# A two-layer attention kernel: one place where TensorE waits for its loads, and one piece of sends per weight group

### Which function is being tuned?

```python
def dice(x, alpha):
    p = sigmoid(x)
    return p * x + (1.0 - p) * alpha * x

def din_attention(target, seq, length, p):          # seq [2048, 200, 16]
    t = broadcast_to(target[:, None, :], seq.shape)
    inp = concatenate([t, seq, t - seq, t * seq], axis=-1)
    h = dice(inp @ p['aW1'] + p['ab1'], p['aal1'])  # 64 -> 16
    h = dice(h @ p['aW2'] + p['ab2'], p['aal2'])    # 16 -> 8
    score = (h @ p['aW3'] + p['ab3'])[..., 0]
    score = where(arange(200)[None, :] < length[:, None], score, 0.0)
    return einsum('bl,bld->bd', score, seq)

pool1 = din_attention(target1_emb, seq1_emb, seq1_len, p)
pool2 = din_attention(target2_emb, seq2_emb, seq2_len, p)
emb = concatenate([user_emb, pool1, target1_emb, pool2, target2_emb], axis=1)
return mlp(emb, p)                                  # 80 -> 32 -> 16 -> 1
```

### What does the change do?

The wait for a slot's tokens, weights and biases, which stood in the slot before, between layer 1 and the score, now stands in the slot itself, after the crossed part of layer 2 and ahead of layer 1. SP sends all eight weight transfers and then all four bias transfers of a group in one iteration out of three, behind one wait for layer 2; before, it sent half of each, then in its next iteration (after that iteration's waits, masks and tokens) the other half.

```diff
-                group, half = s // TW + 1, s % TW
-                if 2 <= group and group * TW < NT and half < 2:
-                    if half == 0:
-                        sp.wait_ge(x2_done, s)
-                    spread_weights(group, half)
-                    load_biases(group, half)
+                group = s // TW + 1
+                if s % TW == 0 and 2 <= group and group * TW < NT:
+                    sp.wait_ge(x2_done, s)
+                    for half in range(2):
+                        spread_weights(group, half)
+                    for half in range(2):
+                        load_biases(group, half)
...
-            def wait_for_loads(s, turn=None):
+            def loads(s, turn):
+
                 tokens = count(16 * (s // RX + 1), turn, 16)
                 spread = count(16 * NG * loads_of_weights(s // TW), turn, 16 * NG) if s % TW == 0 else None
                 biases = count(loads_of_biases(s // TC), turn, 64) if s % TC == 0 else None
-                first_wait(turn)
+                return tokens, spread, biases
+
+            def wait_for_loads(s, turn=None):
+                tokens, spread, biases = loads(s, turn)
                 pe.wait_ge(x_in[s % RX], tokens)
...
                 if s < NT:
                     evacuated = count(2 * s, turn, 12)
+                    loads(s, turn)
                     first_wait(turn)
+                    wait_for_loads(s, turn)
                     if s < TW:
-                        wait_for_loads(s)
                         pe.wait_ge(first_w, s + 1)
...
                     layer1_wide(s, 1)
-                    if TW <= s + 1 < NT:
-                        wait_for_loads(s + 1, turn)
...
                     if turn is not None and s + 1 < TW + TURN:
 
                         count(2 * s, turn, 12), count(2 * s + 2, turn, 12), count(s + 1, turn, 6)
+                        loads(s + 1, turn)
```

### Where does the old version spend its time?

How to read it: one execution, slowest core, us unless ns; L and a number is a source line. 1 busy time by engine, 2 the same in 40 slices (tenths; PEclk the granted TensorE clock), 3 DMA queues, 4 the chain that set the end, 5 groups by cost and what they waited for, 6 DMA issues and landing times.

```text
span 405.4 us, 21261 instructions
## 1 busy us (share of the span) xinstructions
PE 330.1 (81%) x9058; PEld 213.8 (53%) x9058; DVE 250.3 (62%) x1250; ACT 173.3 (43%) x279; POOL 179.3 (44%) x205
## 2 busy tenths in 40 slices
PE   4671496789689799798799979979879979989964
PEld 3440254456366466465456645646556646656642
DVE  5861254467477567586657756737666757767762
ACT  1442053445355255455535535535435555555521
POOL 2606046255255545635655546535553562342420
PEclk9997589999899899999989999989999999999995
DMA  6539926747667767777857777766686786784000
GB/s 176 186 64 300 299 51 195 212 143 228 177 166 214 223 207 225 224 209 210 225 172 219 226 213 198 208 203 198 202 222 187 236 244 180 233 254 135 6 2 1
DMA packets 51409, 75.76 MB, mean 187 GB/s; under 512 B 36384, under 2 KB 38832, under 8 KB 51376
## 3 DMA queue, kind: packets, MB, share of 16 engines
q1 hardware_dynamic: 50512, 74.92, 63.7%
q10 hardware_dynamic: 864, 0.47, 0.6%
HBM read 67.12 MB, written 2.24 MB: 171 GB/s over the span
## 4 chain that ended last, share of the span: by engine, by line
PE 43%; SPq 21%; DMA 15%; DVE 9%; issue 8%; POOL 2%; ACT 0%; ACTq 0%; DVEq 0%; POOLq 0%
SPq L266 13%; PE x L743 8%; PE sc L779 8%; DMA cb<-bias_parts 7%; PE x L717 7%; DMA W<-Wc 6%; DVE junk L586 6%; PE x L764 5%; PE x L734 4%; PE sc L773 4%; SPq L256 3%; SPq L250 2%; POOL Hm L664 2%; PE x L710 2%; PE x L727 2%
## 5 line engine op out<-in xcount | busy, mean ns | idle before, releaser
L664 POOL TENSOR_TENSOR Hm<-H,M 128x800 f32<-128x800 f32 x64 | 110.2, 1722 | 195.0 <-issue 89.0
L586 DVE CUSTOM_DVE_ANT_0 junk<-sc,X 128x200 f32<-128x200 f32 x512 | 151.6, 362 | 61.2 <-PE sc L779 61.2
L401 ACT ACTIVATE G<-x 128x800 f32<-128x800 f32 x128 | 107.3, 838 | 169.4 <-PE x L717 163.1
L578 DVE SCALAR_TENSOR_TENSOR H<-x,ratio,G 128x400 f32<-128x400 f32 x128 | 75.2, 629 | 79.8 <-ACT G L411 79.8
L743 PE MATMUL x<-X,W 64*32 64x200 f32 x2048 | 82.7, 358 | 9.8 <-issue 6.3
L743 PEld LDWEIGHTS x<-X,W 64*32 64x32 f32 x2048 | 46.0, 143 | 54.7 <-issue 51.4
L411 ACT ACTIVATE G<-x 128x400 f32<-128x400 f32 x128 | 57.5, 501 | 34.3 <-PE x L764 34.3
L717 PE MATMUL x<-X,W 64*32 64x200 f32 x2048 | 66.3, 354 | 1.2 <-issue 1.2
L764 PE MATMUL x<-G,BD 64*32 64x400 f32 x1024 | 63.9, 503 | 1.7 <-issue 1.7
L779 PE MATMUL sc<-Hm,W3s 32*64 32x400 f32 x1024 | 57.7, 515 | 0.0
L773 PE MATMUL sc<-M,b3s 32*64 32x400 bf16 x512 | 24.3, 355 | 40.8 <-DMA cb<-bias_parts 14.3
(11 more groups left out here) (97 smaller groups left out, 139.1 us busy)
## 6 DMA issues: line engine op xcount, KB each, us to landing
X<-in_tokens_t SPq DMA_DIRECT2D x64, 800.0 KB, 5.7
M<-mask_rows SPq DMA_DIRECT2D x32, 400.0 KB, 4.5
W<-Wc SPq DMA_DIRECT2D x160, 36.0 KB
mask_rows<-Mc SPq DMA_DIRECT2D x2, 700.0 KB
cb<-bias_parts SPq DMA_DIRECT2D x42, 4.5 KB
cb<-bias_parts SPq DMA_DIRECT2D x40, 9.0 KB
bias_parts<-C3a SPq DMA_DIRECT2D x2, 192.0 KB, 3.1
big<-in_cbig ACTq DMA_DIRECT2D x1, 333.5 KB, 4.0
```

The source lines that it names most:

```text
L401: nc.scalar.activation(G1[:, s % 2, a].rearrange("p (n m) -> p n m", n=2), x1[:, :, 0:W2C], ACT.Silu).then_inc(silu1_done, 1)
L578: nc.vector.scalar_tensor_tensor(out=H2[:, t % 2, half], in0=x2[:, b, 0:W2C], scalar=ratio[:, A_2:A_2 + 1], in1=G2[:, t % 2, half], op0=AL ...
L586: last = nc.vector.tensor_tensor_reduce(out=junk[:, u], in0=sc[:, 2 * c + a, b * L:b * L + L], in1=X[:, t % RX, u * L:u * L + L], scale=1. ...
L664: nc.gpsimd.tensor_tensor(Hm[:, t % 2], H2[:, t % 2], M2[:, t // TM % RM, t % TM], ALU.mult).then_inc(hm_done, 1)
```

### How fast was the old version?

| what | before |
|---|---|
| median of three runs | 404.42 us (402.31 to 408.6) |
| the profiled execution, its span | 407.22 us, 405.4 us |
| TensorE (PE) busy | 330.1 us, 81% |
| VectorE (DVE) busy | 250.3 us, 62% |
| GpSimd (POOL) busy | 179.3 us, 44% |
| ScalarE (ACT) busy | 173.3 us, 43% |
| chain that ended last | PE 43%, SP's queue 21%, DMA 15%, DVE 9%, issue 8% |
| its largest line | SP L266 (sends of weights) 13% |
| SP's queue, waits for pooling before a token load | 68.7 us, 28 times |
| token load, issue to landing | 5.7 us, median of 64 |
| DMA engines busy by the main queue | 63.7% |

### What happened to the run time?

Faster: a run takes 10.4% less time than it did.

The changed kernel takes 360.97 us, the median of four runs (359.96 to 361.94), against 403.37 us before (401.18 to 408.6, four runs): a ratio of 0.8965, 95% interval 0.891 to 0.902. Every ratio here is taken over the fast executions of both kernels, timed in the same session, in which the kernel before had medians of 403.4 to 406.7 us.

What follows compares the result with a forecast made beforehand. TensorE was taken to set the pace at 4.69 us a slot, held once in three slots by waits; 404.4 less 34 us (26, 6 and 2) gave 370 us. It predicted 371 us, range 363 to 384 us.

Steps and rivals of the forecast that it cites:

- the waits between layer 1 and the score are one wait for loads: TensorE between layer 1 and the score: three releasers are one wait for the next group's weights and biases, 29.9 us.
- The step that counted both edits into one margin: Per group's loads: landing at 13.8 us after the slot's start, need at 14.7, so the wait should nearly vanish.
- of the 29.9 us some 26 go: TensorE's waits between layer 1 and the score, over 288 us: some 26 of 29.9 us were to go.
- a tight margin of 0.9 us: From a group's last landing, at 13.8 us of its slot, to TensorE's need at 14.7 us: 0.9 us.
- the groups before 104 us give perhaps 6 more: Groups before 104 us, which have longer waits: perhaps 6 us more gain.
- matmuls that run slow after a wait give about 2: TensorE's matmuls that run slow after a wait: about 2 us of gain.
- The sum: Whole kernel: gains of some 26, perhaps 6 and about 2 us, 34 us off 404.4, giving 370 us.
- The strongest rival: Sends delay tokens, transfers land 2.5 us later, 20 groups wait about 2 us: near 406 us; chance 0.05 within 2%.

### Why was the prediction right in its mechanism and wrong in its size?

The main cause of the 42.4 us: before, the weights and biases of a group landed after TensorE asked for them, by 1.8 us on average over 17 waits, because asking, scoring, pooling, sending and landing formed a loop of some 16 us per group of three slots around 14.1 us of TensorE's work. The change opens that loop; a group now takes 14.16 us in place of 16.17. It was shown by going back and forth: with both edits kept and only the sends begun one slot (4.7 us) later the kernel took 403.2 us, the old time; with the sends begun 1.8 us later by their landing, 363.1 us. TensorE's waits for loads in the steady part went from 29.9 us to none, and 36.2 of the 47.2 us between the two profiled executions lie in that part.

**The forecast that the waits between layer 1 and the score are one wait for loads, and that it goes: right.** The profile had put a part of it down to GpSimd's masked product (11.7 us); it vanished with the others although GpSimd's work is the same, 179.3 us busy in both.

**The step that counted both edits into one margin, later asking and earlier sending: it hid that either nearly suffices.** With the wait moved alone the kernel took 371.8 us, with the sends in one piece alone 368.4 us. Gains of some 32 and 35 us that together give 42: each shortens the same loop, and a loop shorter than TensorE's own work costs nothing more, however much shorter. In the steady part the sends in one piece, alone, left 1.1 us of waits for loads and took 245.4 us from tile 11 to tile 63, as long as both edits together (245.5); the moved wait, alone, left 7.0 us of waits and took 254.4. So beside the sends the moved wait adds margin in the steady part, and its gain lies at the start.

**The term "of the 29.9 us some 26 go", with a tight margin of 0.9 us: mis-sized.** All 29.9 us went, and the loads land 2.7 us ahead of the need on average (1.3 us in the worst group). The forecast took the time to landing (3.19 us, from the start of the last send) from the old train, whose second half left directly behind 800 KB of tokens, and added it to the end of the sends; in the new order the token load is seven microseconds older, and the last landing comes on average 1.8 us after the start of the last send, 1.5 us after its end. In one group of the changed kernel, counted from its slot's start, the sends ended at 10.3 us (10.6 in the forecast), the last landing came at 11.4 (13.8), and the need at 15.0 (14.7). The Trainium skill ("DMA: Bandwidth & Descriptors", section "Queues, rings and completion order") says that on each DMA engine descriptors are consumed in ring order, and that the increment of a semaphore lands only after every earlier write from that engine. The two traces fit it: from the end of the last send to its landing 2.8 us before and 1.5 us after, for the same bytes.

**The term "the groups before 104 us give perhaps 6 more": the largest error.** In the two profiled executions (spans of 405.4 and 358.2 us, 47.2 us apart; the profiled one of before was 3.9 us above its median) the start gave 11.0 us. Of it 6.4 us lie between the second half of layer 1 of the third tile and that of the fourth, a stretch that went from 22.2 to 15.8 us: a wait of 8.8 us for weights and an idle time of 5.6 us at the loop's entry had stood one after the other, and now the loop's entry passes while the weights land. The forecast counted the first as a wait like the others and left out the second behind it. With only that early wait put back, the changed kernel took 366.0 us, 5.0 us more (7.0 us in the spans of the profiled executions). The remaining 4.6 us lie ahead of the loop and in its first pass (0.6 and 4.0 us). In that pass a wait of 1.5 us for weights is gone, and the profile shows less idle time on TensorE without a releaser, 2.5 us in place of 5.6; why that is so stays open.

**The term "matmuls that run slow after a wait give about 2": too small, 6.3 us.** It is what the steady part gained beyond its waits: 36.2 us from tile 11 to tile 63 (281.7 us to 245.5 us), less the 29.9 us. Beyond its waits and 4.68 us a slot the kernel before spent 7.5 us there, nearly all of it in nine slots at and behind five of the waits (2.3 to 3.3 us long); the kernel after spends 1.2 us.

**The sum** by what was measured is 29.9 + 11.0 + 6.3 = 47.2 us for the two profiled executions, where the forecast had 26 + 6 + 2 = 34. Each term was low, so the range, built around 34, was missed on the fast side. The strongest rival, that the sends in one piece delay the tokens and that everything lands later, did half happen: token loads land 6.9 us after issue in place of 5.7 us (medians). But the tokens had six buffers and are still at least 1.1 us early (6.0 us before), so nobody waits for them. Of the spare time in the tokens most is used up: with the sends begun one slot later TensorE waited for tokens too, 3.4 us in seven waits.

### What carries over to other kernels?

When an engine asks for loads just ahead of work whose result lets the loader go on, add up that loop (wait, work, release, sends, landing) and compare it with the engine's own work in the same period: what counts is the difference, either fix that closes it is enough, and the second one buys little more than margin there (here its own gain lay at the start). Measure the margin from landing to need rather than the wait; once it is positive, an earlier send gains next to nothing (here 1.8 us later cost 2.2 us in all, 4.7 us later cost 42 us). Send what is small and urgent ahead of what is large and early, not behind it, and watch what is then sent later: its margin shrinks. And put a wait that must be had beside another one, not ahead of it (that was worth 5.0 us here).

### What did the runs show of the hardware that was not expected?

TensorE stands still for 4.1 to 6.8 us when it enters its loop unrolled six-fold, in all eight kernels traced (5.6 before, 5.7 after), and the profile names nothing that released it; a wait for weights ahead of it adds to it, one behind it runs beside it. The Trainium skill ("Runtime: NRT & Kernel Launch", section "Instruction fetch mechanics") says that prefetch of instructions is sequential and that a taken branch can force a fetch before execution goes on. No run here shows that this is the cause.

Some of the longer waits had a second price in TensorE's clock. The kernel before, in stretches around such a wait (busy us of each engine, then the granted clock, DMA share and GB/s), and two lines of TensorE's timeline there:

```profile
199.00:203.00 4.00, 1.04 (x23) 0.73 (x20) 1.18 (x2) 1.74 (x3) 2.13 (x3) 1.00 1.04 293
203.00:207.00 4.00, 3.93 (x88) 2.14 (x93) 2.36 (x16) 0.00 (x0) 2.93 (x9) 0.57 0.36 101
207.00:211.00 4.00, 3.95 (x124) 2.38 (x113) 1.79 (x9) 2.57 (x4) 0.69 (x1) 1.00 0.86 263
```

```profile
203.07 0.38 PE L773 MATMUL sc<-M,b3s 32*64 32x400 bf16 x8 [3.03 <-POOL Hm L664]
...
205.48 1.58 PE L717 MATMUL x<-X,W 64*32 64x200 f32 x32
```

After 3.03 us without a matmul the granted clock was 0.57 from 203 to 207 us, for the most part the lower of its two levels (1.2 in place of 2.4 GHz), and the 32 matmuls of layer 1's first half took 1.58 us in place of 0.97. The length of the wait alone does not tell: behind one of 2.31 us the granted clock was 0.57 too (302 to 306 us), behind one of 2.85 us it stayed at 1.00 (236 to 240 us). In the kernel with the sends one slot later, which waits up to 2.2 us for weights and biases in every group, the granted clock from 104 to 330 us was 0.99, against 0.96 before and 1.00 after, though these waits sum to 29.4 us, nearly as much as before.
